# A graph kernel in which VectorE sums a tile's last few gathered rows as 4, 8, 12 or 15 slots, in place of 8 or 15

## What was changed

Both branches of VectorE's last group get a second test, so that the group runs on 4 slots where the tail has 1 to 4, on 8 for 5 to 8, on 12 for 9 to 12, and on 15 above. What is cleared beforehand (`clear_tail`), what GpSimd fetches, and the other engines stay as they were. VectorE's program has four copies of the tail group for each tile body in place of two.

```diff
                     with dve.If(in_tail > HALF):
-                        group("T", K=PAIR - 1)
+                        with dve.If(in_tail > HALF + 4):
+                            group("T", K=PAIR - 1)
+                        with dve.Else():
+                            group("T", K=HALF + 4)
                     with dve.Else():
-                        group("T", K=HALF)
+                        with dve.If(in_tail > 4):
+                            group("T", K=HALF)
+                        with dve.Else():
+                            group("T", K=4)
```

## The computation

```python
for l in range(L):
    ht = jnp.einsum('nd,rdo->nro', h, W_rel[l])
    h_rel = segment_sum(ht[src, etype], dst) + h @ W_loop[l] + b_rel[l]
    z = (h @ W_gat[l]).reshape(n, H, DH)
    e = leaky_relu(sum(z * attn_l[l])[src] + sum(z * attn_r[l])[dst], 0.2)
    ex = jnp.exp(e - segment_max(e, dst)[dst])
    alpha = ex / segment_sum(ex, dst)[dst]
    h_gat = segment_sum(alpha[:, :, None] * z[src], dst) + b_gat[l]
    h = relu(concat([h_rel, h_gat]) @ W_fuse + b_fuse)   # layer 0 also has a gate
out = layernorm(x + h)
```

## Where the time went without the edit

| | before |
|---|---|
| median of 3 runs | 3458.62 us (3455.08 to 3458.64) |
| profiled execution: its time, its span | 3457.36 us, 3455.8 us |
| POOL busy / DVE busy | 2443.6 us (71%) / 2688.6 us (78%) |
| chain that ended last, by engine | POOL 38%, issue 32%, DVE 13%, DMA 7% |
| gathers at L615 (H, M1 and M2, T) | 1200, 624, 579 |
| busy in one gather; idle ahead of it, by "issue" | 0.95 us; 0.30 us |
| from 1700 to 1900 us: POOL busy, instructions | 151.25 us, 161 |
| VectorE in all waiting for a gathered head, middle, tail | 127.3, 174.6, 89.0 us |

### Profiler output for the unedited kernel

The page is one execution under the profiler, slowest core; times in us unless marked ns, Lnnn a source line. Parts: engine busy times, 40 slices in busy tenths (PEclk is TensorE's granted clock), DMA queues, the critical chain, the costliest instruction groups (busy, mean ns, idle before and its releaser), DMA issues.

```text
span 3455.8 us, 18860 instructions
## 1 busy us (share of the span) xinstructions
PE 689.0 (20%) x1897; PEld 370.6 (11%) x1897; DVE 2688.6 (78%) x3454; ACT 431.8 (12%) x813; POOL 2443.6 (71%) x2595
## 2 busy tenths in 40 slices
PE   7841121122222221120212112122000000000000
PEld 5420010011111110000000001011000000000000
DVE  7628777888778885787888788886677788877786
ACT  3530110111111111101111111111000000000000
POOL 1457777777777765777777777774777777777766
PEclk9975555555556555555555556556555555555555
DMA  7874455555555554454455455454434344333332
GB/s 271 322 248 130 129 153 153 153 153 152 152 152 152 157 153 119 130 153 145 137 153 152 150 170 157 150 164 137 107 106 106 106 107 107 107 106 107 105 98 77
DMA packets 140989, 499.73 MB, mean 145 GB/s; under 512 B 43525, under 2 KB 50250, under 8 KB 131362
## 3 DMA queue, kind: packets, MB, share of 16 engines
q0 software_dynamic: 127776, 438.20, 43.7%
q1 hardware_dynamic: 13186, 61.26, 4.6%
HBM read 334.80 MB, written 164.52 MB: 144 GB/s over the span
## 4 chain that ended last, share of the span: by engine, by line
POOL 38%; issue 32%; DVE 13%; DMA 7%; PE 3%; POOLq 3%; DVEq 2%; SPq 1%; ACT 1%; ACTq 0%
POOL meta_nat L615 15%; POOL late L615 14%; POOL scratch L615 8%; DVE acc L1440 3%; DMA late<-table,stage_mid 2%; DVE late L1436 2%; DVE scratch L1436 1%; DMA scratch<-table,stage_tail 1%; DMA table<-rows 1%; PE ps_table L919 1%; DVE meta_nat L1436 1%; POOL table L700 1%; DMA meta_nat<-table,stage_head 1%; POOLq L390 1%; DMA table<-rows,stage_id 1%
## 5 line engine op out<-in xcount | busy, mean ns | idle before, releaser
L615 POOL DMA_INDIRECT meta_nat<-table,stage_head x1200 | 1135.8, 946 | 398.7 <-issue 370.8
L615 POOL DMA_INDIRECT late<-table,stage_mid x624 | 590.7, 947 | 190.1 <-issue 189.5
L615 POOL DMA_INDIRECT scratch<-table,stage_tail x579 | 547.9, 946 | 183.6 <-issue 182.0
L1058 PE MATMUL ps_mix<-ident,hr 128*128 128x128 f32 x75 | 35.3, 471 | 1773.5 <-DVE hg L1464 1773.5
L817 ACT ACTIVATE ps_cnt<-logit 128x68 f32<-128x68 f32 x183 | 42.3, 231 | 2727.9 <-DVE logit L1422 2727.9
L1440 DVE TENSOR_REDUCE acc<-meta_nat 128x132 f32<-128x2244 f32 x75 | 306.6, 4088 | 7.7
L1430 DVE TENSOR_REDUCE acc<-meta_nat 128x128 f32<-128x2048 f32 (+1 forms) x75 | 288.1, 3841 | 0.0
L1082 PE MATMUL ps_table<-wrel,hT 128*128 128x512 f32 x400 | 273.0, 847 | 0.0
L1440 DVE TENSOR_REDUCE acc<-scratch 128x132 f32<-128x2112 f32 (+1 forms) x69 | 213.5, 3094 | 7.1
L1430 DVE TENSOR_REDUCE acc<-scratch 128x128 f32<-128x2048 f32 (+1 forms) x69 | 208.8, 3026 | 8.8
L1058 PEld LDWEIGHTS ps_mix<-ident,hr 128*128 128x128 f32 x75 | 13.5, 180 | 1822.1 <-DVE hg L1464 1822.1
(11 more groups left out here) (262 smaller groups left out, 1986.5 us busy)
## 6 DMA issues: line engine op xcount, KB each, us to landing
table<-rows SPq DMA_DIRECT2D x25, 2080.0 KB, 7.0
meta_nat<-table,stage_head POOLq DMA_INDIRECT x1225
late<-table,stage_mid POOLq DMA_INDIRECT x624
scratch<-table,stage_tail POOLq DMA_INDIRECT x579, 2.8
meta<-meta_ranked SPq DMA_DIRECT2D x1, 2449.5 KB, 14.8
wrel<-in_L_gnn_W_rel POOLq DMA_DIRECT2D x2, 1024.0 KB, 13.3
meta_nat<-in_x SPq DMA_DIRECT2D x1, 832.0 KB, 19.6
table<-rows,stage_id POOLq DMA_INDIRECT x50, 7.9
```

What stands on the lines that cost most here:

```text
L615: pool.indirect_dma_start(out=slots[b][:, k, :], out_offset=None, in_=table[l % 2], in_offset=bass.IndirectOffsetOnAxis(ap=index, axis=0)) ...
L1058: pe.transpose(mix[0], hr[:], ident[:])
```

## On the chip

Change in run time: -0.2%.

| | before | changed |
|---|---|---|
| median of 30 runs each | 3459.34 us (3454.67 to 3462.81) | 3452.02 us (3448.96 to 3455.9) |
| ratio, 95% interval | | 0.998 (0.9974 to 0.9985) |
| profiled execution: time, span | 3457.36 us, 3455.8 us | 3452.61 us, 3451.0 us |

What follows compares the result with a forecast made beforehand. GpSimd's gathers were taken to bound the kernel where the change acts. A gain of 0.5 us a layer, 1.5 us in all, less a few tenths for the added branch, gave 3458.6 - 1 = 3457.5 us, range 3451 to 3463 us.

Steps and rivals of the forecast that it cites:

- The bound and the main effect: Whole kernel: GpSimd's 2403 gathers need about 3000 us; VectorE saves some 70 us, nearly all becoming longer waits for gathers.
- The cost of a slot: VectorE's tail group: 0.6 us a slot, so 1.8 us for 15 to 12 slots, 2.4 us for 8 to 4.
- What of it reaches the end: Where VectorE came just in time: 0.5 us gained a layer, 1.5 us in all, less a few tenths for the branch.
- Even there the tail is hardly on the path.: Layers' short last tiles: the tail runs beside the 34.3 us head-gather loop; its saving lengthens a 1.66 or 5.73 us wait.
- The term of 0.5 us a layer: Gain in each layer where VectorE came just in time; 1.5 us in all.
- GpSimd's waits for VectorE as 28.6 us: The saving counts only in these waits, 28.6 us in 11 places, mostly at a layer's short last tiles.
- The small tails: In long tiles VectorE waits for gathers; nearly all its saved work, 2.4 us per 8-to-4 group, becomes longer waits.
- The slower way: Added branches and unused copies cost VectorE 1.7 us in each layer's last four tiles: 20 us, 3478 us; slower, chance 0.06.

## Review

### Why the prediction was nearly right, and where its sum was not

The forecast was 3457.5 us, no change beyond 0.2%; 3452.02 us was measured against 3459.34 us, 7 us faster, where a gain of 1 us was forecast. The measured time lies 1 us above the lower end of the stated range, and the gain, 0.21% by the medians, on the border of "within 0.2%". That it came in so is owed to the width of the range and to luck, as the working gave a fifth or less of the gain.

In what follows a layer has 25 tiles of nodes. A long tile has a head group, a middle group and, mostly, a tail group; a short one, as tiles 14 to 24 are, has no middle group.

**The bound and the main effect: right.** GpSimd, at 0.95 us a gather and 0.30 us of issue, sets the pace, and VectorE's saved time was to become longer waits for gathers, all but what lay where GpSimd waited for VectorE, mostly at a layer's short last tiles. VectorE was busy 78.7 us less (70 forecast), and its waits for gathers grew by 71.9 us. The gathers' own time didn't change. By the Trainium skill, Perfetto Trace Analysis, section DMA Instruction — SWDGE (GPSIMD), the bar of such a DMA ends when its descriptors are made, not when the data has moved. The trace agrees: a bar is 0.95 us long, and the landing comes a median of 2.8 us from the issue.

**The cost of a slot: right.** The forecast said 1.8 us from 15 to 12 slots and 2.4 us from 8 to 4. The groups of 12 and 4 slots measured 1.8 us less than 15 and 2.5 us less than 8 (at L1440 alone 3.86, 3.16, 2.26 and 1.32 us for the four sizes).

**What of it reaches the end: mis-sized, 1.5 us in place of 7.** This step failed: "Even there the tail is hardly on the path." It was read from the last two tiles of layer 2, whose head groups each began after a wait for their gathers, and was carried to all ends of layers. Layer 2 is the special case. In the kernel before, each of its nine head groups of tiles 14 to 22 waited for its gathers, 1.5 to 4.3 us, and none of the 18 in layers 0 and 1 did. In layer 1 VectorE came to such a head group at 2259.29 us right from the tail group of the tile before, the clear and 6 us of a sum over own edges, which layer 2 doesn't have; and GpSimd then waited for that head group, 2.94 us at 2271.87 us. In the changed kernel this wait was 1.65 us. There the tail is on the path. The term of 0.5 us a layer measured 2.3, 2.5 and 2.0 us in the ends of layers 0, 1 and 2 (the last six tiles of each), and 1.5 and 0.3 us more at one long tile of layers 1 and 0.

**The main cause of the gain** is the 15-slot tail group turned into one of 12 in four short tiles near each layer's end, twelve groups in all. With 12 slots in these short tiles alone, and all else as before, the kernel took 0.9988 of the time (0.9979 to 0.9997), 4.2 us less. With 12 slots wherever the tail has 9 to 12, but no 4-slot groups, it took 4.5 us less. In the traces the last six tiles of the three layers need 733.1 to 733.7 us with 15 slots and 726.1 to 728.6 us with 12. As GpSimd's idle time alone, free of the gathers' own speed, this is 253.9 to 255.6 against 248.0 to 249.5 us. The same reduction of 3.1 us added 18 times, once in the 12-slot groups and once in the 4-slot groups, made the changed kernel about 12 and 4 us slower: VectorE's work costs by where it stands. About 0.5 us of a short group's 1.8 us came through, 6.0 us by twelve groups.

**A wait that was overlooked.** The forecast counted GpSimd's waits for VectorE as 28.6 us, those with VectorE named as releaser. In layer 2 there were 1.53, 4.03 and 1.49 us more ahead of the first tail gathers of tiles 20, 21 and 23, booked as "issue". They hang on the tail's indices, which VectorE stages only after the previous tail group. In the profiled executions of all eight kernels (the two here and six variants), tile 21's first tail gather came 3.84 or 3.85 us after the indices were staged, and in tiles 20 and 23 it was 1.47 or 1.48 us wherever GpSimd had stood idle: staged sooner, the gather starts sooner. The wait proper is the small part of the gap: GpSimd was free at 3306.80 us and the indices were there at 3306.99 us; and in the changed kernel they were there 0.9 us before GpSimd had ended its head gathers, yet 2.93 us of idle time followed. In the changed kernel the other two gaps are gone. The three shrank by 3.5 us, of which some 1.5 us came back as longer waits ahead of head gathers (4.57 in place of 3.36 us at tile 24), and layer 2's end is 2.0 us shorter.

**The small tails: nearly worthless, as forecast, but not wholly.** 8 slots turned into 4 alone saved VectorE 45.4 us and left the kernel at 1.0 of its time (0.9991 to 1.0009). In the traces the last of these tails is felt: in layer 1 GpSimd waited 1.92 us for VectorE at the head gathers of the second tile behind it (tile 13), and this wait is gone, which makes the stretch 1.5 us shorter, and 0.3 us in layer 0. A time of 1.8 us is within what the timed runs can't resolve, so it rests on the traces alone.

**The slower way: didn't happen.** The forecast priced the longer program at up to 20 us. With the four branches and copies but the old sizes the kernel took 1.0002 of the time (0.9993 to 1.0011), and VectorE's idle time ahead of the clear of a tile was 126.4 us in 75 tiles, against 127.3 us before.

**What stays open.** Once the indices were staged, GpSimd's first tail gather came 1.5 us later in one tile (3271.87 to 3273.35 us) and 3.8 us later in another (3306.99 to 3310.83 us). No run tells why it takes so long, nor why the two tiles differ. Nor does a run separate why VectorE is late in layers 0 and 1 and not in layer 2; layer 2 has no own-edge sum, but a normalisation of some 5 us behind the head group, so the sum is a possible reason, not a shown one.

### What to carry to other kernels

When an engine off the main path is made faster, look for the bottleneck engine's waits stage by stage, and in each ask which work leads up to the wait without a pause; two tiles at the very end of a kernel don't stand for the ends of all stages. A wait that the profile books as "issue" may be a wait for another engine's small product, here a list of 15 indices that is copied behind a long group: gaps well above the usual 0.30 us give it away. Of 79 us of VectorE work removed, 7 us arrived, most of them from 12 of the 36 groups that were made smaller.

### What the runs showed of the hardware

- Reductions and multiplies over the same elements differ in rate. From 1188 to 2112 elements a partition the reduction at L1440, which reads one element every 1040 bytes, takes 1.60 us more, 1.74 ns an element, and the multiply at L1436, which reads runs of 132 adjacent elements, 0.96 us, 1.04 ns. The Trainium skill, Vector Engine (DVE) Microarchitecture Reference, section 5.2, Measured stream behaviour on trn2, has 1.04 ns a column for built-in operations with one or two sources, and 1.73 ns for a program of which one source hops 4 KiB every element. The traces come out at both numbers, the second with a hop of 1040 bytes.
- The same gather isn't equally fast in every execution. GpSimd's busy time for the same 2595 instructions was 2443.6 to 2444.4 us in four profiled executions and 2449.7 to 2452.0 us in the other four, a mean of 946 to 947 ns a gather against 948 to 950. With the path on GpSimd this shifts a whole run by some 6 us, as much as the change itself: the executions of the kernel before went from 3456.43 to 3466.28 us on one chip. So single spans can't be compared to a few us; stretches of one stage and idle times can. Whether it depends on the kernel, the traces don't tell: each kernel has one.
- The setup before the first gather varies too. In the changed kernel's profiled execution the first tile's head gathers began at 219.04 us, and before at 215.57 us, although the setup is the same in both. So the spans differ by 4.8 us only, where the medians differ by 7.3 us.
- A gather that waits on another engine's small product can start a fixed time after it, which the profile books as "issue": 3.84 or 3.85 us in one tile in all eight profiled executions, 1.47 or 1.48 us in two others.
